# A two-layer attention and expert kernel: the second attention keeps h turned, and the shared expert reads it from there

## The chip, the cores and the metric

The kernel runs on one core of one Trainium2 chip. A time is microseconds (us) on the device from the start to the end of one execution, and the number compared is the median of several executions. PE is TensorE (PEld its weight loads), ACT ScalarE, DVE VectorE, POOL GpSimd, SP the engine that issues most DMAs.

## The reference, cut to what matters

Everything is f32. There are 16 blocks of 128 tokens with 256 features (`D`).

```python
x = x + xattn0(layernorm(x), ctx, ...)      # layer 0: attention, 16 heads
x = x + moe0(layernorm(x), ...)             # 14 experts, hidden 512, top 2
x = x + xattn1(layernorm(x), ctx, ...)      # layer 1: attention, 16 heads
x = x + moe1(layernorm(x), ...)             # layer 1: shared expert and top 2 of 8

def moe1(xf):                               # xf = h = layernorm(x), (2048, 256)
    shared = new_gelu(xf @ Wfc_s + bfc_s) @ Wproj_s + bproj_s      # hidden 1024
    probs = softmax(xf @ Wr)                                       # 8 experts
    p, i = top_k(probs, 2); p = p / sum(p)
    routed = sum over the two chosen experts e of p * (new_gelu(xf @ Wfc[e] + bfc[e]) @ Wproj[e] + bproj[e])
    return shared + routed
```

## The kernel before, in words

The program is a row of stages with a barrier of all engines between them: `attention0`, `route_and_project`, `experts` (layer 0), `attention1`, `shared_expert`, `experts` (layer 1). Inside a stage each engine has a stream written out by hand, and semaphores tie the streams together. A residual tile and a layer-norm tile of all 16 blocks stay in SBUF for the whole program: `c["X"]` and `c["Hn"]`, each 128 partitions x 16 x 256.

TensorE contracts over partitions. A tile h of a block has tokens on its partitions, so it must be turned (features on the partitions) before a product with weights: two transposes of 128x128 on PE into PSUM, and a copy from PSUM to SBUF.

**attention1** is software-pipelined over blocks; the four stages of a block lie in four rounds of the loops over b. POOL's `layer_norm(b)` (L939 to L947) writes h of block b to `c["Hn"][:, b]`. It is the last step of a block before the router: SP's `store_h(b)` (L896) sends it to the DRAM tensor `token_rows`, from which the experts gather rows; PE's `turn_h(b)` (L1056 to L1064) transposes it into PSUM bank `IN`; ACT's `h_out(b)` (L1143 to L1147) copies that to one small tile `hT`; PE's `logits(b)` (L1066) multiplies `hT` by the router's weights, and DVE's `logits_out(b)` copies the 8 logits to `LG`. Before all this, `c["Hn"][:, b]` still holds layer 0's h of the block, which DVE's `combine(b)` adds to the output of layer 0's experts, four rounds before `layer_norm(b)` replaces it.

POOL's round is `normed(b + 2)`, `add_moe(b + 3)`, `layer_norm(b - 1)`, `v_in(b + 1)`. SP's round is eight loads of keys, one load of values, a load of layer 0's expert outputs (`fetch(b + 4)`) and `store_h(b - 5)`; the last five stores follow the loop.

**shared_expert** runs on two tracks. PE, ACT and DVE do the shared expert by blocks n: `turn(n)` transposes `c["Hn"][:, n]` again (L1723), ACT's `in_out(n)` copies it to `xT[n % 2]` (L1766), `up(n)` makes 8 groups f of 2 matmuls (L1732) into four rotating PSUM banks `HB`, ACT's `tile(n)` applies gelu with the bias (L1773), `down(n)` makes 8 matmuls from `hid` into `Y` (L1741), DVE adds `Y` to `X` (L1792). PE's order is `turn(0)`, `turn(1)`, `up(0)`, and then for each n: `up(n + 1)`, `turn(n + 2)`, `down(n)`, and for n from 2 to 9 four small products for the routing tables (L1521). Group f of `up` waits until gelu has emptied the bank that group f - 4 filled. On ACT, before `tile(0)`, there are `in_out(0)`, `in_out(1)`, the exponential of the router (it waits for DVE's `diff`), and an activation that brings in the table of gelu. DVE's `route_slots` computes the routing beside this. SP loads all experts' weights (16 MB). POOL's `gather_first` waits for the routing and for all 16 stores of h, then gathers the rows of the first two expert slots.

**experts** then runs 39 slots of 128 rows; it reuses `c["Hn"]` as its hidden tile.

Of the kernel before, what the change touches and what calls it, by code (L numbers as in the profile page):

```python
# [13 lines left out]
P = 128  # L14
# [36 lines left out]
def build(nc, a, out):  # L51

    with ExitStack() as top:
# [40 lines left out]
        c["x_stored"] = nc.alloc_semaphore("x_stored")  # L94
        c["hn_stored"] = [nc.alloc_semaphore(f"hn_stored{layer}") for layer in range(2)]

# [37 lines left out]
def attention0(nc, sem, alloc, a, c, weights, moe):  # L134

    E = moe.E
    with ExitStack() as stack:
# [87 lines left out]
        def _(sp):  # L225
# [23 lines left out]
            def store_h(b):  # L249
                sp.wait_ge(h_ready, b + 1)  # L250
                sp.dma_start(token_rows(c["hn"], b), c["Hn"][:, b]).then_inc(c["hn_stored"][0], 16)

# [573 lines left out]
def attention1(nc, sem, alloc, a, c, routing, shared, moe):  # L826

    E = moe.E
    with ExitStack() as stack:
# [22 lines left out]
        nm, nma = sb("nm", [P, 1]), sb("nma", [P, 1])  # L852
        hT = sb("hT", [P, DC, P])
        bank = [stack.enter_context(nc.psum_tensor(f"attn1_bank{i}", [P, 512], F32)) for i in range(8)]
# [34 lines left out]
        @block.sync  # L889
        def _(sp):  # L890
            def fetch(b):
                if b >= 4:
                    sp.wait_ge(xadd_ready, b - 3)
                sp.dma_start(y[b % 4][:], token_outputs(c["yg"], b)).then_inc(y_got[b % 4], 16)

            def store_h(b):  # L896
                sp.wait_ge(h_ready, b + 1)
                sp.dma_start(token_rows(c["hn"], b), c["Hn"][:, b]).then_inc(c["hn_stored"][1], 16)

            for b in range(4):  # L900
                fetch(b)
            sp.wait_ge(kzero_ready, 2)
            for i in two:
                sp.wait_ge(c["kv_stored"][i], 16 * (B // 2))
            for b in range(B):
                par = b % 2
                if b >= 2:
                    sp.wait_ge(s_done, b - 1)
                for m in range(8):
                    rows = slice(HD * m, HD * m + HD)  # L910
                    sp.dma_start(kside[par][rows, :, m % 2], c["kv"][b, rows, 0:D].rearrange("p (c s) -> p c s", c=DC)
                                 ).then_inc(k_loaded[par], 16)
                if b >= 2:
                    sp.wait_ge(v_ready, b - 1)
                sp.dma_start(v_sb[par][:], c["kv"][b, :, D:2 * D]).then_inc(v_loaded[par], 16)
                if has(b + 4):
                    fetch(b + 4)
                if has(b - 5):
                    store_h(b - 5)
                if b == 3:  # L920
                    load_shared(sp, a, shared)
            for b in range(B - 5, B):
                store_h(b)

        @block.gpsimd
        def _(pool):
# [12 lines left out]
            def layer_norm(b):  # L939
                pool.wait_ge(mv_ready, b + 1)  # L940
                pool.tensor_scalar(ve[:], mv[b % 2][:, 1:2], EPS, None, ALU.add).then_inc(ve_ready, 1)
                pool.wait_ge(ve_ready, b + 1)
                pool.tensor_tensor(rs[:], ve[:], c["mhalf"][:, 0:1], ALU.pow).then_inc(rs_ready, 1)
                pool.wait_ge(rs_ready, b + 1)
                pool.tensor_scalar(nm[:], mv[b % 2][:, 0:1], rs[:], -1.0, ALU.mult, ALU.mult).then_inc(nm_ready, 1)
                pool.wait_ge(nm_ready, b + 1)
                pool.tensor_scalar(c["Hn"][:, b], c["X"][:, b], rs[:], nm[:], ALU.mult, ALU.add).then_inc(h_ready, 1)  # L947

# [31 lines left out]
        def _(pe):  # L980
# [75 lines left out]
            def turn_h(b):  # L1056
                pe.wait_ge(h_ready, b + 1)
                if has(b + 3):
                    pe.wait_ge(q_ready, b + 4)
                else:  # L1060
                    pe.wait_ge(hT_ready, b)
                for i in range(DC):
                    last = pe.transpose(IN[:, i * P:(i + 1) * P], c["Hn"][:, b, i * P:(i + 1) * P], c["ident"][:])
                last.then_inc(hT_done, 1)  # L1064

            def logits(b):  # L1066
# [5 lines left out]
                for i in range(DC):  # L1072
                    last = pe.matmul(Y[:, 0:E], hT[:, i], wr[:, i], start=(i == 0), stop=(i == DC - 1))
                last.then_inc(lg_done, 1)
# [31 lines left out]
        def _(act):  # L1106
# [36 lines left out]
            def h_out(b):  # L1143
                act.wait_ge(hT_done, b + 1)
                if b >= 1:
                    act.wait_ge(lg_done, b)
                act.activation(hT[:].rearrange("p c t -> p (c t)"), IN[:, 0:D], ACT.Copy).then_inc(hT_ready, 1)  # L1147

# [401 lines left out]
def gather_first(pool, c, routing, moe, weights, made):  # L1550

    pool.wait_ge(made, 4)
    pool.wait_ge(c["hn_stored"][moe.layer], 16 * B)
    for n in range(2):
# [116 lines left out]
def shared_expert(nc, sem, alloc, c, moe, routing, weights, shared, out):  # L1671
# [3 lines left out]
    with ExitStack() as stack:  # L1675
        sb = alloc(stack)
        two = range(2)
        xT = [sb(f"xT{i}", [P, DC, P]) for i in two]
        hid = [sb(f"hid{i}", [P, FC, P]) for i in two]
# [6 lines left out]
                        for k in (r["hot"][0], r["hot"][1], r["tmp"], r["over"])]  # L1686
        bank = [stack.enter_context(nc.psum_tensor(f"shared_bank{i}", [P, 512], F32)) for i in range(8)]
        T, R, HB, Y = bank[0], bank[1], bank[2:6], bank[6:8]
        slots_of = R[:, 2 * B * moe.E:2 * B * moe.E + 2 * S]
# [3 lines left out]
        bias_added = sem("bias_added")  # L1693
        xT_done, xT_ready = sem("xT_done"), sem("xT_ready")
        hid_done, hid_ready = sem("hid_done"), sem("hid_ready")
# [22 lines left out]
        def _(pe):  # L1718
            def turn(n):
                if n >= 1:  # L1720
                    pe.wait_ge(xT_ready, n)
                for i in range(DC):
                    last = pe.transpose(T[:, i * P:(i + 1) * P], c["Hn"][:, n, i * P:(i + 1) * P], c["ident"][:])  # L1723
                last.then_inc(xT_done, 1)

            def up(n):
                pe.wait_ge(xT_ready, n + 1)
                for f in range(FC):
                    if FC * n + f >= 4:
                        pe.wait_ge(hid_ready, FC * n + f - 3)  # L1730
                    for i in range(DC):
                        last = pe.matmul(HB[f % 4][:, 0:P], w1[:, i, f * P:(f + 1) * P], xT[n % 2][:, i],  # L1732
                                         start=(i == 0), stop=(i == DC - 1))
# [9 lines left out]

            turn(0)
            turn(1)
            pe.wait_ge(shared["loaded"], 16 * 3)
            up(0)
            for n in range(N):
                if n + 1 < N:
                    up(n + 1)  # L1750
                if n == 0:
                    route_ranks(pe, c, moe, r, R, both_ready, ranks_done)
                if n + 2 < N:
                    turn(n + 2)
                down(n)
# [5 lines left out]
        def _(act):  # L1761
            def in_out(n):
                act.wait_ge(xT_done, n + 1)
                if n >= 2:
                    act.wait_ge(hid_done, FC * (n - 1))
                act.activation(xT[n % 2][:].rearrange("p c t -> p (c t)"), T[:, 0:D], ACT.Copy).then_inc(xT_ready, 1)  # L1766

            def tile(n):
# [6 lines left out]

            in_out(0)
            in_out(1)
            act.wait_ge(diff_ready, 1)
# [3 lines left out]
            for n in range(1, N):  # L1782
                tile(n)
                if n + 1 < N:
                    in_out(n + 1)

# [236 lines left out]
```

## Time and profile before

| | |
|---|---|
| runs | 989.75, 990.82, 995.11 us (median 990.82) |
| the profiled execution | 990.0 us, span of the records 988.0 us |
| PE busy | 925.1 us (94%) |
| DVE, ACT, POOL busy | 512.6, 500.4, 437.8 us |
| attention1 | 427 to 562 us |
| shared_expert | 563.5 to 690.3 us |
| experts of layer 1 | 691.6 us to the end |

The busy time of PE includes the overlap of matmuls that follow each other, so the time between two starts tells more than a duration. One f32 matmul appears as two records; one transpose as one record. PEclk is the clock that TensorE was granted, as a share of 2.4 GHz: 1.00 or 0.50.

### The profile page before, as it was taken

The page shows a single profiled execution, that of the slowest core. Times are in us where ns is not written, and L with a number is a line of the kernel's source. Part 1 is how long each engine was busy: PE and PEld are TensorE (multiplying, and loading weights), DVE is VectorE, ACT ScalarE, POOL GpSimd, SP SyncE. Part 2 cuts the span into 40 slices and gives each one's busy share as a digit, 9 for nine tenths or more (in the row PEclk, how much of TensorE's full clock was granted, in tenths as well). Part 3 has the DMA queues.
Part 4 walks back from the last instruction along what each step waited for, and adds up shares of the span by engine and source line. Part 5 has one row for each costly group of instructions (what it writes and reads, how often), then busy time and mean ns, then how long its engine had stood idle before and what let it go on. Part 6 is the DMA issues. An engine that isn't in the chain of part 4 may idle for free. (4 is left out here: it accounts for less than half of the span.)

```text
span 988.0 us, 25475 instructions
## 1 busy us (share of the span) xinstructions
PE 925.1 (94%) x7420; PEld 830.2 (84%) x7421; DVE 512.6 (52%) x2151; ACT 500.4 (51%) x1424; POOL 437.8 (44%) x570
## 2 busy tenths in 40 slices
PE   6999999788999999489999799999999999999996
PEld 4788887677999999367888599998899999999996
DVE  3988887653444344269999553310333433333331
ACT  3877777323434334179999343343443433434432
POOL 6788875103555555436564330000334444444433
PEclk9999999899999999879999799999999999999999
DMA  8875653493222222333321199010111111111110
GB/s 264 251 227 178 212 180 109 136 339 123 69 70 73 70 69 69 95 131 104 88 76 45 61 376 330 18 33 22 38 54 54 51 53 50 50 49 53 53 33 1
DMA packets 98858, 107.62 MB, mean 109 GB/s; under 512 B 9891, under 2 KB 84281, under 8 KB 98523
## 3 DMA queue, kind: packets, MB, share of 16 engines
q1 hardware_dynamic: 88448, 81.02, 25.5%
q0 software_dynamic: 9936, 25.32, 8.5%
q8 instruction: 40, 0.66, 0.3%
q10 hardware_dynamic: 394, 0.31, 0.2%
q14 instruction: 40, 0.32, 0.1%
HBM read 86.94 MB, written 21.50 MB: 110 GB/s over the span
## 5 line engine op out<-in xcount | busy, mean ns | idle before, releaser
L1903 PEld LDWEIGHTS experts_bank<-xT,wp 128*128 128x128 f32 x1968 | 235.7, 194 | 8.4 <-issue 4.3
L1903 PE MATMUL experts_bank<-xT,wp 128*128 128x128 f32 x1968 | 236.4, 277 | 3.8 <-DVE wp L1962 3.8
L1945 ACT ACTIVATE Hn<-experts_bank,vecT 128x128 f32<-128x128 f32 x312 | 114.6, 368 | 167.4 <-PE experts_bank L1903 146.3
L1546 POOL DMA_INDIRECT rows<-token_rows,src x84 | 82.7, 984 | 199.1 <-DVE dst L1541 119.7
L1913 PE MATMUL experts_bank<-w,Hn 128*128 x624 | 142.6, 382 | 0.2 <-issue 0.2
L1962 DVE COPY wp<-w 128x1024 f32 x123 | 90.0, 733 | 96.0 <-PE experts_bank L1903 95.1
L1913 PEld LDWEIGHTS experts_bank<-w,Hn 128*128 128x128 f32 x624 | 115.5, 190 | 15.8 <-issue 0.4
L1945 ACT ACTIVATE hid<-experts_bank,vecT 128x128 f32<-128x128 f32 x180 | 66.2, 368 | 101.4 <-PE experts_bank L1903 91.8
L1913 PE MATMUL experts_bank<-w,hid 128*128 x360 | 85.0, 379 | 0.0
L1127 ACT ACTIVATE E<-U,mn 128x128 f32<-128x128 f32 x256 | 79.6, 391 | 3.2 <-DVE mn L1194 3.2
L1856 POOL DMA_INDIRECT out_dram<-yb,dst x39 | 41.1, 1055 | 90.1 <-DVE yb L1985 90.1
L613 ACT ACTIVATE E<-U,mn 128x128 f32<-128x128 f32 x256 | 80.1, 401 | 0.8 <-DVE mn L730 0.8
L1773 ACT ACTIVATE hid<-shared_bank,vecT 128x128 f32<-128x128 f32 x128 | 47.0, 368 | 64.7 <-PE shared_bank L1732 56.9
L1853 POOL DMA_INDIRECT token_outputs<-yb,dst x45 | 51.5, 1144 | 61.4 <-DVE yb L1976 61.4
L311 POOL TENSOR_TENSOR fs<-fs,amb 128x1024 f32<-128x1024 f32 x32 | 75.6, 2368 | 0.5 <-DVE amb L677 0.5
L1982 DVE TENSOR_TENSOR yb<-experts_bank,b 128x256 f32<-128x256 f32 x39 | 16.6, 424 | 110.5 <-PE experts_bank L1913 110.5
L1864 POOL DMA_INDIRECT X<-out_dram,dst x39 | 42.3, 1084 | 65.6 <-DMA out_dram<-yb,dst 62.5
L1913 PEld LDWEIGHTS experts_bank<-w,hid 128*128 128x128 f32 x360 | 65.0, 190 | 7.0
L1194 DVE CUSTOM_DVE_ANT_0 U<-attn_bank,M 128x128 f32<-128x128 f32 x256 | 57.8, 286 | 7.6 <-PE attn_bank L1009 7.5
L1732 PE MATMUL shared_bank<-xT,w_shared 128*128 128x128 f32 x512 | 61.3, 279 | 0.0
L730 DVE CUSTOM_DVE_ANT_0 U<-attn_bank,fs 128x128 f32<-128x128 f32 x256 | 57.4, 285 | 6.1 <-PE attn_bank L454 6.1
L1732 PEld LDWEIGHTS shared_bank<-xT,w_shared 128*128 128x128 f32 x512 | 60.3, 196 | 0.3
(266 smaller groups left out, 1556.7 us busy)
## 6 DMA issues: line engine op xcount, KB each, us to landing
fs<-in_fside_Bx16xSxS_dram SPq DMA_DIRECT2D x32, 512.0 KB, 4.6
w<-in_L_ffn_w_dram SPq DMA_DIRECT2D x28, 512.0 KB, 5.4
w<-in_L_ffn_Wfc_dram SPq DMA_DIRECT2D x8, 1024.0 KB, 13.8
w<-in_L_ffn_Wproj_dram SPq DMA_DIRECT2D x8, 1024.0 KB, 12.6
ctx<-in_ctx_dram SPq DMA_DIRECT2D x32, 128.0 KB, 5.2
token_rows<-Hn SPq DMA_DIRECT2D x32, 128.0 KB, 3.0
keys_values<-WT SPq DMA_DIRECT2D x16, 256.0 KB, 3.9
y<-token_outputs SPq DMA_DIRECT2D x16, 256.0 KB, 3.1
```

What stands on the lines that cost most here:

```text
L311: pool.tensor_tensor(fs[b % 2][:, heads], fs[b % 2][:, heads], bcast(amb[:, b:b + 1], [P, 8, P]), ALU.add).then_inc(bias_ready[half], 1)
L613: last = act.activation(E_[:, h], U[:, h], ACT.Exp, bias=mn[b % 2][:, h:h + 1], scale=-1.0)
L730: last = dve.tensor_tensor_reduce(U[:, h], scores_of(h), fs[b % 2][:, h], -twice, BIG, ALU.add, ALU.min, mn[b % 2][:, h:h + 1])
L1127: last = act.activation(E_[:, h], U[:, h], ACT.Exp, bias=mn[b % 2][:, h:h + 1], scale=-1.0)
L1194: last = dve.tensor_tensor_reduce(U[:, h], scores_of(h), c["M1"][:], -1.0, BIG, ALU.add, ALU.min, mn[b % 2][:, h:h + 1])
L1546: pool.indirect_dma_start(out=weights["rows"][:, n % 2], out_offset=None, in_=c["hn"], in_offset=bass.IndirectOffsetOnAxis(ap=routing["src ...
L1732: last = pe.matmul(HB[f % 4][:, 0:P], w1[:, i, f * P:(f + 1) * P], xT[n % 2][:, i], start=(i == 0), stop=(i == DC - 1))
L1853: pool.indirect_dma_start(out=c["yg"], out_offset=at_rows, in_=yb[n % 2][:], in_offset=None).then_inc(y_stored[n % 2], 16)
L1903: last = pe.matmul(HB[f % 4][:, 0:P], piece[:, i, (f % CF) * P:(f % CF + 1) * P], xT[par][:, i], start=(i == 0), stop=(i == DC - 1))
L1913: last = pe.matmul(Y[par][:, 0:D], hid[par][:, f], weights["w2"][:, bass.ds(e * (FC * D) + f * D, D)], start=(f == 0), stop=(f == FC - 1))
L1945: act.activation(hid[par][:, f], HB[f % 4][:, 0:P], moe.act, bias=bias).then_inc(hid_ready, 1)
L1962: dve.tensor_copy(wp[par if NP == 1 else q][:], of[:, :, q * PIECE:(q + 1) * PIECE]).then_inc(wp_ready, 1)
```

## The change

In attention1, `layer_norm(b)` writes h to one of three row tiles `hrow[b % 3]` in place of `c["Hn"][:, b]`; the store and the transposes read it there. `h_out(b)` copies the turned h to `c["Hn"][:, b]` in place of `hT`, and no longer waits for the router product of the block before. `logits(b)` reads it there. `layer_norm(b)` waits, from b = 3 on, for the transposes and for the store of block b - 3. The stores count on three semaphores. In shared_expert `turn`, `in_out`, `xT` and their semaphores go, `up(n)` reads `c["Hn"][:, n]`, and one PSUM bank fewer is taken. `gather_first` waits for three semaphores in place of one.

```diff
-        hT = sb("hT", [P, DC, P])
+        hrow = [sb(f"hrow{i}", [P, D]) for i in range(3)]
...
             def store_h(b):
                 sp.wait_ge(h_ready, b + 1)
-                sp.dma_start(token_rows(c["hn"], b), c["Hn"][:, b]).then_inc(c["hn_stored"][1], 16)
+                sp.dma_start(token_rows(c["hn"], b), hrow[b % 3][:]).then_inc(c["hn_stored"][1][b % 3], 16)
...
                 pool.wait_ge(nm_ready, b + 1)
-                pool.tensor_scalar(c["Hn"][:, b], c["X"][:, b], rs[:], nm[:], ALU.mult, ALU.add).then_inc(h_ready, 1)
+                if b >= 3:
+                    pool.wait_ge(hT_done, b - 2)
+                    pool.wait_ge(c["hn_stored"][1][b % 3], 16 * (b // 3))
+                pool.tensor_scalar(hrow[b % 3][:], c["X"][:, b], rs[:], nm[:], ALU.mult, ALU.add).then_inc(h_ready, 1)
...
-                    last = pe.transpose(IN[:, i * P:(i + 1) * P], c["Hn"][:, b, i * P:(i + 1) * P], c["ident"][:])
+                    last = pe.transpose(IN[:, i * P:(i + 1) * P], hrow[b % 3][:, i * P:(i + 1) * P], c["ident"][:])
...
-                    last = pe.matmul(Y[:, 0:E], hT[:, i], wr[:, i], start=(i == 0), stop=(i == DC - 1))
+                    last = pe.matmul(Y[:, 0:E], c["Hn"][:, b, i * P:(i + 1) * P], wr[:, i], start=(i == 0), stop=(i == DC - 1))
...
             def h_out(b):
                 act.wait_ge(hT_done, b + 1)
-                if b >= 1:
-                    act.wait_ge(lg_done, b)
-                act.activation(hT[:].rearrange("p c t -> p (c t)"), IN[:, 0:D], ACT.Copy).then_inc(hT_ready, 1)
+                act.activation(c["Hn"][:, b], IN[:, 0:D], ACT.Copy).then_inc(hT_ready, 1)
...
 def gather_first(pool, c, routing, moe, weights, made):
     pool.wait_ge(made, 4)
-    pool.wait_ge(c["hn_stored"][moe.layer], 16 * B)
+    stored = c["hn_stored"][moe.layer]
+    for i, sem in enumerate(stored):
+        pool.wait_ge(sem, 16 * ((B + len(stored) - 1 - i) // len(stored)))
...
@@ shared_expert
-        xT = [sb(f"xT{i}", [P, DC, P]) for i in two]
...
-            def turn(n):
-                if n >= 1:
-                    pe.wait_ge(xT_ready, n)
-                for i in range(DC):
-                    last = pe.transpose(T[:, i * P:(i + 1) * P], c["Hn"][:, n, i * P:(i + 1) * P], c["ident"][:])
-                last.then_inc(xT_done, 1)
-
             def up(n):
-                pe.wait_ge(xT_ready, n + 1)
...
-                        last = pe.matmul(HB[f % 4][:, 0:P], w1[:, i, f * P:(f + 1) * P], xT[n % 2][:, i],
+                        last = pe.matmul(HB[f % 4][:, 0:P], w1[:, i, f * P:(f + 1) * P], c["Hn"][:, n, i * P:(i + 1) * P],
...
-            turn(0)
-            turn(1)
             pe.wait_ge(shared["loaded"], 16 * 3)
             up(0)
             for n in range(N):
...
-                if n + 2 < N:
-                    turn(n + 2)
                 down(n)
...
-            def in_out(n):
-                act.wait_ge(xT_done, n + 1)
-                if n >= 2:
-                    act.wait_ge(hid_done, FC * (n - 1))
-                act.activation(xT[n % 2][:].rearrange("p c t -> p (c t)"), T[:, 0:D], ACT.Copy).then_inc(xT_ready, 1)
...
-            in_out(0)
-            in_out(1)
             act.wait_ge(diff_ready, 1)
...
             for n in range(1, N):
                 tile(n)
-                if n + 1 < N:
-                    in_out(n + 1)
```

## Rows read from the trace of the kernel before

**Rows 1.** Waits between 563 and 700 us (who for whom: total, times, longest)

```profile
DVE X L1792 <- PE shared_bank L1741: 79.3, 15, 6.8
...
ACT hid L1773 <- PE shared_bank L1732: 56.9, 15, 4.4
```

**Rows 2.** A stretch of the shared expert (busy us of each engine, PEclk, DMA share, GB/s)

```profile
613.00:621.00 8.00, 8.00 (x59) 7.59 (x59) 2.91 (x13) 3.08 (x10) 0.00 (x0) 1.00 0.21 73
```

**Rows 3.** TensorE's timeline over one block, n = 1 and 2 (start, us, records)

```profile
585.05 3.73 PE L1732 MATMUL shared_bank<-xT,w_shared 128*128 128x128 f32 x32
588.62 0.38 PE L1723 MATMUL shared_bank<-ident,Hn 128*128 128x128 f32 x2
588.84 3.62 PE L1741 MATMUL shared_bank<-w_shared,hid 128*128 128x256 f32 x16
592.30 0.34 PE L1521 MATMUL shared_bank<-hot,cnt 128*128 128x78 f32 x2
```

**Rows 4.** Timeline of the head of shared_expert, PE, ACT and DVE

```profile
563.58 0.66 PE L1723 MATMUL shared_bank<-ident,Hn 128*128 128x128 f32 x2 [1.42 <-PEq L66]
...
564.71 0.69 PE L1723 MATMUL shared_bank<-ident,Hn 128*128 128x128 f32 x2 [0.47 <-ACT xT L1766]
...
564.80 0.42 DVE L1423 TENSOR_TENSOR diff<-top 128x16 f32<-128x16 f32 x1
...
565.43 0.38 ACT L1766 ACTIVATE xT<-shared_bank 128x256 f32<-128x256 f32 x1 [0.78 <-PE shared_bank L1723]
...
565.72 0.21 ACT L1779 ACTIVATE e<-diff 128x16 f32<-128x16 f32 x1
...
567.35 1.02 ACT L1773 ACTIVATE hid<-shared_bank,vecT 128x128 f32<-128x128 f32 x3
...
569.53 0.70 DVE L1433 TENSOR_TENSOR both<-hot,hot 128x128 f32<-128x128 f32 x1
```

**Rows 5.** TensorE's timeline from 562 us

```profile
565.19 8.66 PE L1732 MATMUL shared_bank<-xT,w_shared 128*128 128x128 f32 x64
573.69 0.39 PE L1399 MATMUL shared_bank<-both,before 128*128 128x128 f32 x2
```

**Rows 6.** Stretches at the heads of shared_expert and experts, PEclk behind POOL

```profile
567.20:568.00 0.80, 0.80 (x6) 0.80 (x6) 0.73 (x4) 0.75 (x5) 0.80 (x3) 0.50 0.98 396
568.00:568.80 0.80, 0.80 (x9) 0.80 (x9) 0.80 (x2) 0.64 (x2) 0.80 (x2) 0.99 1.05 374
...
689.80:694.10 4.30, 0.63 (x4) 0.42 (x4) 2.14 (x5) 0.20 (x1) 1.25 (x2) 1.00 0.10 32
...
694.90:697.30 2.40, 2.40 (x13) 2.40 (x13) 0.00 (x0) 0.99 (x3) 1.01 (x1) 0.50 0.36 97
697.30:698.10 0.80, 0.80 (x8) 0.80 (x7) 0.19 (x1) 0.31 (x2) 0.00 (x0) 0.74 0.10 36
```

**Rows 7.** SP's timeline in attention1: the first store of h

```profile
454.11 0.47 SPq L898 DMA_DIRECT2D token_rows<-Hn  x1
```

**Rows 8.** Landing times of those stores, from the view of L898

```profile
DMA to landing us min/median/max: 1.7/2.5/4.0
```

**Rows 9.** POOL's timeline in attention1: block 3's layer norm, and the next round

```profile
467.51 0.26 POOL L945 TENSOR_SCALAR nm<-mv,rs 128x1 f32<-128x1 f32 x1
467.88 0.56 POOL L947 TENSOR_SCALAR Hn<-X,rs,nm 128x256 f32<-128x256 f32 x1
...
471.00 0.23 POOL L929 TENSOR_SCALAR vea<-mva 128x1 f32<-128x1 f32 x1 [2.22 <-DVE mva L1187]
...
471.99 0.26 POOL L933 TENSOR_SCALAR nma<-mva,rsa 128x1 f32<-128x1 f32 x1
472.36 0.56 POOL L937 TENSOR_SCALAR xn<-X,rsa,nma 128x256 f32<-128x256 f32 x1
```

**Rows 10.** One round of attention1

```profile
470.00:477.80 7.80, 7.78 (x98) 6.35 (x94) 7.66 (x45) 7.54 (x25) 4.68 (x11) 1.00 0.30 88
```

**Rows 11.** Full timeline behind the routing: the gather of the first slot

```profile
651.81 1.13 POOL L1546 DMA_INDIRECT rows<-token_rows,src  x1 [76.18 <-DVE dst L1541]
```

More of the change, by code:

```diff
@@ L94, in build @@
         c["x_stored"] = nc.alloc_semaphore("x_stored")
-        c["hn_stored"] = [nc.alloc_semaphore(f"hn_stored{layer}") for layer in range(2)]
+        c["hn_stored"] = [[nc.alloc_semaphore(f"hn_stored{layer}_{i}") for i in range(n)] for layer, n in ((0, 1), (1, 3))]
         moe0 = Moe(0, 14, 512, a["L0_ffn_w1"], a["L0_ffn_w2"], a["L0_ffn_b2"], ACT.Gelu)
@@ L250, in store_h @@
                 sp.wait_ge(h_ready, b + 1)
-                sp.dma_start(token_rows(c["hn"], b), c["Hn"][:, b]).then_inc(c["hn_stored"][0], 16)
+                sp.dma_start(token_rows(c["hn"], b), c["Hn"][:, b]).then_inc(c["hn_stored"][0][0], 16)
             load_fs(0, 0)
@@ L1686, in shared_expert @@
                         for k in (r["hot"][0], r["hot"][1], r["tmp"], r["over"])]
-        bank = [stack.enter_context(nc.psum_tensor(f"shared_bank{i}", [P, 512], F32)) for i in range(8)]
-        T, R, HB, Y = bank[0], bank[1], bank[2:6], bank[6:8]
+        bank = [stack.enter_context(nc.psum_tensor(f"shared_bank{i}", [P, 512], F32)) for i in range(7)]
+        R, HB, Y = bank[0], bank[1:5], bank[5:7]
         slots_of = R[:, 2 * B * moe.E:2 * B * moe.E + 2 * S]
@@ L1693, in shared_expert @@
         bias_added = sem("bias_added")
-        xT_done, xT_ready = sem("xT_done"), sem("xT_ready")
         hid_done, hid_ready = sem("hid_done"), sem("hid_ready")
```

## The prediction

> **What bounds the kernel now.** I read the page first: PE is busy 94% of the span. Then I asked which waits end in the shared expert [rows 1]. The reader should see who is absent. DVE waits for PE's `down`, ACT waits for PE's `up`, and apart from the first two blocks no row has PE waiting for ACT or DVE. The windows say the same: 8.00 of 8.00 us of PE, ACT 3.1 us, DVE 2.9 us [rows 2]. So in this stage every microsecond taken off PE's stream comes off the stage, as long as nothing else ends later.
>
> Third, the timeline of one block gives prices by starts, which leave the pipelining out [rows 3]. `up` takes from 585.05 to 588.62: 3.57 us for 32 records, 0.1116 us each. The two transposes take from 588.62 to 588.84: 0.22 us. `down` takes 3.46 us. Behind the shared expert comes a barrier, and then the experts, in which PE is again the chain; so a stage that ends earlier moves the end of the kernel.
>
> **The change, part by part.**
>
> *Transposes inside the loop.* Of 16 pairs, 14 (n = 2 to 15) lie between an `up` and a `down` at full clock. 14 x 0.22 = 3.1 us. What would `down` wait for instead? It needs the gelu of block n, which ACT ended while `up(n + 1)` ran: ACT has some 3.5 us of gelu in a block of 7.25 us. So it is nearly all gained. Bounds: 0.19 to 0.22 us a pair, 2.7 to 3.1 us.
>
> A rule of the Trainium skill gives another price. "TensorE: Matmul & The Clock Gate", section Back-to-back issue gap, has about 81 ns for each matmul of 128 columns in a stream of weight loads and matmuls. The row has 0.22 us for two transposes, 110 ns each [rows 3]. By the page 28 of them would be 2.3 us, an estimate, in place of 3.1; where a trace has the duration, it goes into the sum.
>
> *The 14 copies `in_out` on ACT.* At 0.38 us each [rows 4] (one of them stands there) they are 5 us of ACT, all beside PE's work; worth nothing by themselves, since ACT is busy less than half of this stage [rows 2]. If that cover were gone they would be a gain, not a loss.
>
> *The head of the stage.* PE starts the first pair at 563.58, waits for the copy, starts the second at 564.71 [rows 4], and `up(0)` at 565.19 [rows 5]. Without them `up(0)` can start where the first transposes did, near 563.6: SP issues the loads of the shared weights two rounds ahead of the first store of h, which is at 454.11 [rows 7], and h is in place before the barrier. That is 1.6 us earlier. But not all of it can be kept, because group f = 4 of `up(0)` needs a PSUM bank emptied by the first gelu. ACT's road to it is: `diff` ends on DVE at 565.22, then the exponential, the load of gelu's table, then gelu from 567.35, 1.63 us behind the exponential's start [rows 4]. That began at 565.72, held by the second copy (565.43 + 0.38); without the copy it begins at about 565.33, right behind `diff`. So the first gelu moves by 0.4 us only, to about 566.95, and ends at 567.3.
>
> Where was PE before? It ran at half clock, 0.223 us a record, until 568.0 [rows 6]. From 565.19 that is 12.6 records; 16 are needed before f = 4, and the other 3.4 take 0.38 us at full clock: f = 4 began at 568.4. As a cross-check, 12.6 + (573.69 - 568.0) / 0.1116 = 63.6, against the 64 records of [rows 5]. After: 16 records at half clock from 563.6 reach 567.2, ACT's bank is free at about 567.35, so f = 4 begins at 567.4: 1.0 us earlier, if the clock is up by then. If it rises at 568.0 again, 0.6 us more run at half rate and 0.3 us are lost: 0.7 us. I take 0.8. Bounds: 0.7, and 1.6 if ACT's start turns out not to hold PE.
>
> *The router tables.* The first routing product comes on PE at 573.69 [rows 5] and would come a microsecond earlier; the DVE step before it ends at 570.2 [rows 4], so over 2 us of cover stay. The later ones (n = 2 to 9) follow DVE's marks, which begin when `down(n - 1)` ends and are part of DVE's 2.9 us of a stretch of 8 [rows 2], so that they move with PE. The waits of `gather_first` become three in place of one, at 651.8 us [rows 11], 38 us before PE ends the stage at about 689.8: nothing. The expert weights load beside the first blocks; from 613 to 621 us the DMA engines are down to 0.21 [rows 2], 70 us before the experts begin: nothing.
>
> *Attention1: what POOL now waits for.* Block b's layer norm waits for the transposes and the store of block b - 3. The store of block 0 is issued at 454.11 [rows 7] and stores land within 1.7 to 4.0 us [rows 8], by 458.1 at the latest; block 3's layer norm runs at 467.88 [rows 9]. That is 9.8 us of slack, and all blocks repeat it with the round of 7.8 us; in the tail the stores are issued as soon as h is ready and the layer norms lie further apart. PE transposed block b - 3 more than a round earlier. So no stall, only the handling of two more waits. A neighbour prices it: `normed` has one wait more between L933 and L937 than `layer_norm` between L945 and L947; both gaps are 0.11 us (472.25 to 472.36, 467.77 to 467.88), alike to the 0.01 us of the view [rows 9]. Twice 0.01 us at most, on an engine that then stands idle 2.22 us for DVE [rows 9]. Queued behind it on POOL is `v_in`, for which SP and PE wait; 0.02 us does not reach them. Only the last layer norm lies on the path to the barrier: 0.02 us lost.
>
> *Attention1: the rest.* The store, transposes and copy have the sizes and engines they had. `h_out` waits for one semaphore less, that of the product of the block before, which was over before; between 0 and 0.03 us a round. ACT is busy 7.54 of 7.80 us in a round and DVE 7.66 [rows 10], so 0 to 0.4 us over 16 blocks could be gained. I take 0.
>
> *Head of the last stage.* PE stands nearly idle from 689.8 to 694.1, then its clock is 0.50 till about 697.7 [rows 6]: about 3.3 us at half rate, some 1.6 us lost. Everything here moves earlier together and I take no change. But when the clock falls and rises depends on more than this code: bounds 1.6 us gained (it does not fall) and 1.7 us lost (it stays low twice as long).
>
> Where the clock turns is also what the Trainium skill speaks of: "TensorE: Matmul & The Clock Gate", Part 1, says that the clock monitor runs freely and does not start over with the kernel, so that the point of the turn differs from run to run. Both turns above are one execution's [rows 6]; by the page either bound may come, and the middle stays.
>
> *Sum.* 3.1 + 0.8 + 0 = 3.9 us. The profiled execution took 990.0 us, span 988.0, the median is 990.82, 0.8 us above; the same is taken off. 990.82 - 3.9 = 986.9 us, 0.4% less.
>
> **Rivals.**
>
> *B, more than the sum.* The head gives 1.6 (ACT does not hold), the attention rounds 0.4, and the clock at the experts' head does not fall, 1.6: 3.1 + 1.6 + 0.4 + 1.6 = 6.7 us, 984.1. For it: PE's idle time before the experts is broken by a burst of 0.63 us [rows 6]. Against it: three favours at once; two of them would give about 5.5, 985.3.
>
> *C, the clock eats part.* The clock at a head stays low for one more stretch like that of [rows 6]: 3.9 - 1.7 = 2.2 us, 988.6; at both heads 0.5 us, 990.3. For it: f = 4 of `up(0)` now waits for ACT, so PE pauses where it ran through before. Against: the pause is 0.2 us.
>
> *D, the other side: the ring of three row tiles.* SP's store of block b - 3 sits in SP's queue behind eight key loads and three waits. If it landed after 13.8 us in place of 4.0, POOL would stop in `layer_norm`, `v_in` and the next `normed` would come late, PE's `bring` and `outputs` behind them. Past 9.8 us of slack and 2.2 us of POOL's idle time each microsecond costs one a block. To be slower than before it must cost over 3.9 us, 0.3 us in each of 13 blocks; slower by 0.5% takes 0.7 us: 990.82 + 5 = 996. Against it: the longest landing of 16 was 4.0 us [rows 8].
>
> *E, the change does not do what it says* (PE's stream has gaps of another cause where the transposes were, so that the period stays 7.25 us). Then only the head is left, 990.0. Against it: [rows 2] show no gap.
>
> **Chances.** A (the sum, 985.8 to 987.8) 0.58; B 0.24; C 0.12; D 0.03; E 0.03. A measurement of this kernel can tell about 0.5%, 5 us, from no change, and the forecast is just short of that. B lies beyond it, and a little of A's spread (0.03): faster 0.27; D: slower 0.03; same 0.70. The range takes in most of B and C: 984.3 to 989.8.
>
> **What would show it.** In the trace after: no L1723 and L1766 rows; the distance between two `up` starts in a block without routing products 7.03 us in place of 7.25; the first `up` near 563.6 and then a short pause before its ninth matmul, ended by ACT; gelu from about 567.0; the store of h and the layer norm as far apart as before and no idle time of POOL for DMA; the stage 3.9 us shorter. Wrong: a wait of POOL for `token_rows`, a round of attention1 over 7.8 us, or a clock at 0.50 for longer than 4.5 us after 563.6.

## The result, and the profile after

The changed kernel takes 986.15 us (median of 20 runs, 984.65 to 991.29) against 990.49 us before (20 runs): ratio 0.9957, 95% interval 0.9943 to 0.9970. That is 4.3 us less (3.0 to 5.6 by the interval); 3.9 us were forecast. The profiled execution has a span of 984.7 us.

The page of the changed kernel: ACT is busy 5.6 us less than before and PE 2.5 us less; PE is the bound as before.

```profile
span 984.7 us, 25364 instructions
...
PE 922.6 (94%) x7388; PEld 827.9 (84%) x7389; DVE 512.1 (52%) x2151; ACT 494.8 (50%) x1408; POOL 437.2 (44%) x570
```

TensorE's timeline of the shared expert, head and the blocks n = 1 and 2 (start, us, records), for [rows 3 to 5]:

```profile
564.62 9.41 PE L1726 MATMUL shared_bank<-Hn,w_shared 128*128 128x128 f32 x64 [1.43 <-PEq L66]
573.87 0.39 PE L1401 MATMUL shared_bank<-both,before 128*128 128x128 f32 x2
...
584.79 3.73 PE L1726 MATMUL shared_bank<-Hn,w_shared 128*128 128x128 f32 x32
588.37 3.62 PE L1735 MATMUL shared_bank<-w_shared,hid 128*128 128x256 f32 x16
591.82 0.34 PE L1523 MATMUL shared_bank<-hot,cnt 128*128 128x78 f32 x2
```

The reader should take two differences. The block: 584.79 to 591.82 is 7.03 us; before it was 585.05 to 592.30, 7.25 us [rows 3]. `down` starts where the transposes did and nothing waits. The head: from PE's first record of the stage to the first routing product it is 573.87 - 564.62 = 9.25 us; before 573.69 - 563.58 = 10.11 us [rows 4, 5]. Part of this second difference is the clock, which rose 3.9 us into the stage here and 4.4 us before; the experiment on the head takes the two apart.

The same head on the full timeline. The weight load at 568.34 is that of f = 4, the first that waits for ACT:

```profile
565.84 0.42 DVE L1425 TENSOR_TENSOR diff<-top 128x16 f32<-128x16 f32 x1
...
566.30 0.22 ACT L1761 ACTIVATE e<-diff 128x16 f32<-128x16 f32 x1 [4.18 <-DVE diff L1425]
566.53 1.28 ACT L1762 ACT_TABLE_LOAD   x1
...
567.93 6.50 ACT L1757 ACTIVATE hid<-shared_bank,vecT 128x128 f32<-128x128 f32 x16
568.34 5.50 PEld L1726 LDWEIGHTS shared_bank<-Hn,w_shared 128*128 128x128 f32 x48 [0.27 <-ACT hid L1757]
```

From the stage's start, the first gelu comes at 3.31 us; before at 3.77 us [rows 4].

The stage itself, to the end of the last `down`: 122.28 us (564.62 to 679.83 + 7.07) against 126.20 us (563.58 to 689.78). Of the 3.3 us between the two spans, then, 3.92 came from this stage. The rest is no part of the change: the records of attention1 begin 1.20 us later (419.85 against 418.65), in front of which both kernels run the same instructions; attention1 takes 144.77 against 144.93 us; and the experts of layer 1, from the last `down` to the end, 297.8 against 298.2 us.

Attention1 in the changed kernel, POOL's timeline, for [rows 9]:

```profile
469.77 0.26 POOL L946 TENSOR_SCALAR nm<-mv,rs 128x1 f32<-128x1 f32 x1
470.13 0.56 POOL L951 TENSOR_SCALAR hrow<-X,rs,nm 128x256 f32<-128x256 f32 x1
473.27 0.23 POOL L930 TENSOR_SCALAR vea<-mva 128x1 f32<-128x1 f32 x1 [2.24 <-DVE mva L1189]
```

The gap between L946 and L951, in which the two new waits lie, is 0.10 us (470.03 to 470.13); it was 0.11. POOL still stands idle 2.24 us for DVE right after. No row has POOL waiting for a store.

### The profile page after: what moved, and what is told of

Read it like the earlier page. It is cut to its first block and busy times, and to the rows that moved or that the text cites. A ratio compares the mean times of both kernels' runs of the same rounds, so it can differ in the third digit from the quotient of the medians.

```text
span 984.7 us, 25364 instructions
## 1 busy us (share of the span) xinstructions
PE 922.6 (94%) x7388; PEld 827.9 (84%) x7389; DVE 512.1 (52%) x2151; ACT 494.8 (50%) x1408; POOL 437.2 (44%) x570
## 5 line engine op out<-in xcount | busy, mean ns | idle before, releaser
L1726 PE MATMUL shared_bank<-Hn,w_shared 128*128 128x128 f32 x512 | 62.1, 281 | 1.4 <-PEq L66 1.4
L1726 PEld LDWEIGHTS shared_bank<-Hn,w_shared 128*128 128x128 f32 x512 | 60.6, 196 | 2.1 <-issue 1.5
```

## The experiments

One table for what follows, all from the timelines of PE. Attention1 runs from its first record to the first of the shared expert; the head from there to the first routing product; the rest from there to the end of the last `down`. "Clock up" is when PEclk went from 0.50 to 1.00, from the first record of the shared expert.

| kernel | attention1 | head | rest of the stage | clock up | ratio to before (95%) |
|---|---|---|---|---|---|
| before | 144.93 | 10.11 | 116.09 | 4.44 | 1 |
| changed | 144.77 | 9.25 | 113.03 | 3.89 | 0.9957 (0.9943 to 0.9970) |
| a_again (changed, control) | 145.04 | 9.55 | 113.03 | 4.50 | 0.9964 (0.9944 to 0.9983) |
| a_turns1 | 144.83 | 9.25 | 116.09 | 3.88 | 0.9983 (0.9966 to 1.0000) |
| a_turns4 | 145.10 | 9.60 | 125.26 | 4.60 | 1.0111 (1.0076 to 1.0147) |
| a_copies4 | 144.85 | 9.47 | 113.03 | 4.34 | 0.9962 (0.9943 to 0.9981) |
| a_head | 145.10 | 10.17 | 113.03 | 4.56 | 0.9964 (0.9945 to 0.9983) |
| a_attn_before | 145.01 | 9.56 | 113.04 | 4.53 | 0.9957 (0.9940 to 0.9974) |
| a_ring2 | 145.02 | 9.54 | 113.04 | 4.49 | 0.9959 (0.9938 to 0.9980) |
| v_order | 145.29 | 9.67 | 113.03 | 4.75 | 0.9930 (0.9904 to 0.9955) |
| v_order_warm | 144.76 | 9.19 | 113.04 | 3.53 | 0.9898 (0.9874 to 0.9923) |
| v_order_warm_again | 145.15 | 10.14 | 113.03 | 5.75 | 0.9920 (0.9895 to 0.9945) |
| v_tail_warm | 144.27 | 9.20 | 113.04 | 3.79 | 0.9896 (0.9870 to 0.9922) |

The intervals are 1.3 to 3.6 us wide to either side, so the small terms must be read from the traces. The column of the rest of the stage repeats to 0.01 us, which makes it a scale.

**Transposes put back, four pairs and one.**

```diff
+                if n + 2 < N:
+                    for _ in range(4):              # a_turns1: range(1)
+                        for i in range(DC):
+                            pe.transpose(T[:, i * P:(i + 1) * P], c["Hn"][:, n + 2, i * P:(i + 1) * P], c["ident"][:])
                 down(n)
```

> The changed kernel with four pairs of transposes of h between up(n + 1) and down(n), for n = 0 to 13, into a spare PSUM bank that nobody reads: 112 transposes and no copy. It leaves out nothing. Theory 1 (what left the loop is time of PE's stream, 0.22 us a pair): a block grows by 0.88 us against the changed kernel, the stage by 12.3 us; against the kernel before, 12.3 - 4.3 = 8.0 us more, ratio about 1.008, and the distance between two starts of up in a block without routing products is 7.03 + 0.88 = 7.91 us. Theory 2 (the pair filled time that PE would have lost anyway, or the gain came from ACT's copies): a block grows by clearly less than 0.88 us, and the ratio stays at or under 1.000.

Measured: 1001.23 us, ratio 1.0111. PE's timeline of one block:

```profile
582.45 1.04 PE L1748 MATMUL shared_bank<-ident,Hn 128*128 128x128 f32 x8
583.33 3.62 PE L1735 MATMUL shared_bank<-w_shared,hid 128*128 128x256 f32 x16
586.78 3.73 PE L1726 MATMUL shared_bank<-Hn,w_shared 128*128 128x128 f32 x32
590.35 1.04 PE L1748 MATMUL shared_bank<-ident,Hn 128*128 128x128 f32 x8
```

582.45 to 590.35 is 7.90 us, and the rest of the stage grew by 12.23 us: 0.218 us a pair, 109 ns a transpose. Theory 1 holds and theory 2 falls: nothing of a pair is hidden. The ratio lies above the 1.008 of the sum, which is at the edge of the interval; most of what lies between them is not in this stage. Of the 2.4 us by which it exceeds the sum (10.4 us over the kernel before, 8.0 expected), its trace shows 0.35 in the head, against the changed kernel's, and 1.0 in the first 64 records of the last stage (9.85 against 8.85 us), where PEclk was 0.50 from 702.2 to 709.1 us, 6.8 us long, in place of 691.4 to 694.8 in the changed kernel. The rest, with four runs, stays open.

> The changed kernel with one pair of transposes of h put back between up(n + 1) and down(n), for n = 0 to 13, into a spare bank and without a copy. It leaves out nothing. Theory 1 (0.22 us a pair): 3.1 us more than the control beside it, ratio to the kernel before 0.999. Theory 2 (a single pair, unlike four, partly fills a gap): less than 2 us.

Measured: 989.56 us, control on the same chip 987.45: 2.1 us more, too near to the interval to tell 3.1 from less than 2. The trace tells: the rest of the stage went from 113.03 to 116.09, the very number of the kernel before. A single pair costs 3.06 / 14 = 0.219 us, as each of four does: theory 1.

> The changed kernel itself, as the control beside the next two on the same chip. Expected: ratio 0.996 to the kernel before, stage of the shared expert 122.3 to 122.6 us from PE's first record to the end of its last down.

Measured: 987.45 us, ratio 0.9964; stage 122.58 us.

**Copies put back.**

```diff
             for n in range(1, N):
                 tile(n)
+                if n + 1 < N:
+                    for k in range(4):
+                        if n > 1 or k >= 2:
+                            act.wait_ge(copied, 4 * (n - 1) + k - 1)
+                        act.activation(xT[k % 2][:].rearrange("p c t -> p (c t)"), c["Hn"][:, n + 1], ACT.Copy
+                                       ).then_inc(copied, 1)
```

> The changed kernel with four copies of 128x256 on ACT after each gelu tile n = 1 to 14, where one in_out copy was before: 56 copies, some 20 us of ACT, no transposes. It leaves out nothing. Theory 1 (ACT has room): the block stays at 7.03 us, the time at the changed kernel's, ratio to the kernel before 0.996. Theory 2 (the copies were what cost, 0.22 us each): 56 x 0.22 = 12 us more than the changed kernel, ratio about 1.008.

Measured: 987.65 us, ratio 0.9962. The stretch from 613 to 621 us (busy us of PE, PEld, DVE, ACT, POOL, then PEclk, DMA share, GB/s):

```profile
613.00:621.00 8.00, 8.00 (x60) 7.59 (x59) 2.91 (x13) 4.23 (x13) 0.00 (x0) 1.00 0.47 174
```

ACT has 4.23 us of work in place of 3.1 [rows 2] and the rest of the stage is 113.03 us still. The copies were free; theory 2 falls. (These copies read SBUF, where `in_out` read a PSUM bank and waited for PE. In a_turns1 the transposes alone, without a copy, bring back all of the 3.06 us.)

**The head put back.**

```diff
+            for n in two:
+                if n == 1:
+                    pe.wait_ge(xT_ready, 1)
+                for i in range(DC):
+                    last = pe.transpose(T[:, i * P:(i + 1) * P], c["Hn"][:, n, i * P:(i + 1) * P], c["ident"][:])
+                last.then_inc(xT_done, 1)
             pe.wait_ge(shared["loaded"], 16 * 3)
             up(0)
...
+            for n in two:
+                act.wait_ge(xT_done, n + 1)
+                act.activation(xT[n][:].rearrange("p c t -> p (c t)"), T[:, 0:D], ACT.Copy).then_inc(xT_ready, 1)
             act.wait_ge(diff_ready, 1)
```

> The changed kernel with only the head of the shared expert put back: two pairs of transposes, the wait of the second for the copy of the first, two copies on ACT ahead of the exponential. It leaves out nothing. Theory 1: the head is worth 0.7 to 1.0 us, so the stage starts up(0) 1.6 us after its first transposes, and gets 0.8 us longer than the changed kernel's 122.3 us (from PE's first record to the end of its last down); ratio to the kernel before about 0.9965. Theory 2 (ACT's start did not hold PE): 1.6 us, a stage of 123.9 us, ratio 0.9973.

Measured: 987.40 us, ratio 0.9964, the same as the control's; the interval can't see 0.8 us. The timeline of PE shows `up(0)` 1.61 us behind the first transposes, as before:

```profile
564.29 0.66 PE L1744 MATMUL shared_bank<-ident,Hn 128*128 128x128 f32 x2 [1.43 <-PEq L66]
565.42 0.69 PE L1744 MATMUL shared_bank<-ident,Hn 128*128 128x128 f32 x2 [0.47 <-ACT xT L1770]
565.90 8.71 PE L1728 MATMUL shared_bank<-Hn,w_shared 128*128 128x128 f32 x64
574.46 0.39 PE L1401 MATMUL shared_bank<-both,before 128*128 128x128 f32 x2
```

The stage is 123.20 us, 0.92 longer than the changed kernel's and 0.62 longer than the control's; 1.6 us (theory 2) falls. Over all traces the head is 10.11 and 10.17 us with the transposes in it, and 9.19 to 10.14 us in the eleven kernels without. The column "clock up" orders the eleven. Up at 3.9 us or sooner: 9.19 to 9.25 us. Up at 4.34 to 4.60: 9.47 to 9.60. Up at 4.75: 9.67. Up at 5.75: 10.14. So past 3.7 us, when the first gelu lets PE go on, each us of the low clock costs half a us; before it the clock hardly matters, since PE waits for gelu either way.

The two kernels with the head in place had the clock up at 4.44 and 4.56 us. Set beside the five without it at 4.34 to 4.60 (mean 9.54), the head is worth 10.14 - 9.54 = 0.60 us. The pair of traces shows 0.86 because the clock rose 0.55 us sooner in the changed kernel's. That is the execution's doing and not the change's: the control, the same kernel, had it up at 4.50, and the two executions of the kernel v_order_warm at 3.53 and 5.75. The changed kernel's clock and its control's:

```profile
566.50:568.50 2.00, 2.00 (x10) 1.73 (x9) 1.97 (x30) 1.97 (x6) 2.00 (x4) 0.50 1.00 401
568.50:569.50 1.00, 1.00 (x9) 1.00 (x10) 0.97 (x2) 0.91 (x4) 1.00 (x2) 1.00 1.02 382
...
568.50:569.50 1.00, 1.00 (x5) 0.76 (x4) 0.93 (x7) 0.96 (x4) 1.00 (x3) 0.50 0.99 399
569.50:570.50 1.00, 1.00 (x11) 1.00 (x10) 1.00 (x2) 0.58 (x2) 1.00 (x2) 0.99 1.07 374
```

And the longest head without transposes, v_order_warm_again:

```profile
564.80:566.80 2.00, 1.95 (x9) 1.98 (x10) 1.91 (x23) 0.25 (x2) 1.98 (x9) 0.50 0.43 49
...
568.80:569.80 1.00, 1.00 (x5) 1.00 (x6) 0.96 (x2) 0.49 (x2) 1.00 (x2) 0.50 1.00 366
569.80:570.80 1.00, 1.00 (x7) 1.00 (x7) 0.96 (x3) 0.48 (x2) 1.00 (x3) 0.60 1.10 386
```

There PEclk is 0.50 until some 5.8 us into the stage.

**Attention1 as before, with the new shared expert.** `attention1` is the function of the kernel before, and the semaphores of the stores are one again.

> The attention1 of the kernel before (h in rows, hT) with the shared expert of the changed kernel. The shared expert then multiplies h that is not turned: this kernel does another product of the same shapes. It isolates what attention1 gives or costs. Theory 1 (the three row tiles and their waits cost nothing and win nothing): the changed kernel's time, ratio 0.996 to the kernel before, rounds of attention1 of 7.78 us in both. Theory 2 (the ring costs something that the shared expert's gain hides, say 0.05 us a round): 0.8 us less than the changed kernel, rounds shorter than 7.78. Theory 3 (the dropped wait of h_out wins): longer rounds than in the changed kernel.

Measured: 986.63 us, ratio 0.9957, the changed kernel's own. Ten rounds of attention1, between two starts of `scores`, take 78.14 us before, 78.12 in the changed kernel and 78.13 here; the whole of attention1 is 144.93, 144.77 and 145.01 us, and lies between 144.76 and 145.29 us in every kernel of the table but the last. The whole hides two effects of the clock, of a us each: from the first record to the first router product it is 32.86 us before and 33.92 in the changed kernel, and the tail makes up for it. The router product of block 12, from which the tail is measured to the shared expert, in the kernel before, the changed kernel and a_attn_before:

```profile
544.76 0.51 PE L1073 MATMUL attn_bank<-gT,hT 128*128 128x8 f32 x4
...
546.99 0.51 PE L1077 MATMUL attn_bank<-gT,Hn 128*128 128x8 f32 x4
...
546.97 0.51 PE L1073 MATMUL attn_bank<-gT,hT 128*128 128x8 f32 x4
```

That is 18.82 us before (to 563.58), 17.63 in the changed kernel (to 564.62), where PEclk fell at 561.7 in place of 554.4, and 18.81 in a_attn_before (to 565.78). The control and a_ring2, with the new attention1 and a fall of the clock as early in the tail as before, take 18.82 us too. So at a like clock old and new agree to 0.01 us. Theory 1: it gives and costs nothing.

**Two row tiles in place of three.**

```diff
...
-                if b >= 3:
-                    pool.wait_ge(hT_done, b - 2)
-                    pool.wait_ge(c["hn_stored"][1][b % 3], 16 * (b // 3))
+                if b >= 2:
+                    pool.wait_ge(hT_done, b - 1)
+                    pool.wait_ge(c["hn_stored"][1][b % 2], 16 * (b // 2))
...
```

> The changed kernel with two row tiles in place of three: layer_norm(b) waits for the transposes and the store of block b - 2, issued 6.0 us before it in the kernel before. It leaves out nothing. Theory 1 (a store lands within 4.0 us): the wait stays covered by 2 us, no idle time of POOL for the store, rounds of attention1 of 7.78 us, the changed kernel's time, ratio to the kernel before 0.996. Theory D (the ring's wait costs): POOL stops for token_rows in every round, and the more so with the ring shorter by one; rounds over 7.8 us, ratio over 0.998.

Measured: 987.20 us, ratio 0.9959. The view of the stores in that kernel:

```profile
L899 SPq DMA_DIRECT2D token_rows<-hrow x16: 319/438/467, 456.1 to 562.0; - x16
...
DMA to landing us min/median/max: 1.7/2.6/4.0
```

Ten rounds take 78.14 us, and POOL's only waits in attention1 are for DVE. Even one tile less costs nothing; a store lands in 4 us at most. Rival D falls.

**Three versions that go further, one of them run twice.** In the changed kernel PE starts the experts with two turns and then waits 1.7 us for DVE, which copies two turned tiles before it copies the first piece of the weights:

```profile
688.74 0.63 PE L1868 MATMUL experts_bank<-ident,rows 128*128 128x128 f32 x4 [1.84 <-PEq L66]
691.07 9.01 PE L1883 MATMUL experts_bank<-xT,wp 128*128 128x128 f32 x64 [1.70 <-DVE wp L1942]
699.92 0.38 PE L1868 MATMUL experts_bank<-ident,rows 128*128 128x128 f32 x2
```

```diff
-            def bring_w1(n, par):
+            def bring_w1(n, par, pieces=None):
...
-                for q in range(NP):
+                for q in range(NP) if pieces is None else pieces:
...
-            in_out(0, 0)
-            in_out(1, 1)
             dve.wait_ge(weights["loaded"], 32 * E)
             dve.wait_ge(weights["b2_loaded"], 16)
-            bring_w1(0, 0)
+            bring_w1(0, 0, [0])
+            in_out(0, 0)
+            if NP > 1:
+                bring_w1(0, 0, range(1, NP))
+            in_out(1, 1)
             bring_w1(1, 1)
...
             turn(1, 1, 0)
+            for _ in range(8):                      # v_order_warm and v_tail_warm
+                pe.transpose(Y[1][:, 0:P], c["ident"][:], c["ident"][:])
...
+            def fill(b, n):                         # v_tail_warm alone, in attention1
+                if b > B:
+                    for i in range(n):
+                        pe.transpose(TE[:, (i % 4) * P:(i % 4 + 1) * P], c["ident"][:], c["ident"][:])
...
                 if has(b):
                     scores(b)
+                fill(b, 6 if b == B + 1 else 12)
...
```

> The changed kernel with another order on DVE at the start of both expert stages: the first piece of w1 is copied before the turned rows, and these before the second piece. It leaves out nothing. Theory 1 (PE's first up waits for DVE's chain of two xT copies, a value load and the copy of w1, 1.7 us idle in the changed kernel): PE starts the first up some 0.8 us earlier after its transposes, in each of the two stages; 1.6 us less than the changed kernel, ratio to the kernel before 0.994. Theory 2 (the wait has another cause, such as the value load): the start does not move, ratio 0.996.

Measured: 985.48 us, ratio 0.9930. The head of the last stage:

```profile
694.70 0.63 PE L1868 MATMUL experts_bank<-ident,rows 128*128 128x128 f32 x4 [1.84 <-PEq L66]
696.66 7.38 PE L1883 MATMUL experts_bank<-xT,wp 128*128 128x128 f32 x64 [1.32 <-DVE xT L1934]
703.88 0.38 PE L1868 MATMUL experts_bank<-ident,rows 128*128 128x128 f32 x2
```

PE starts `up` 1.96 us after its transposes in place of 2.33: 0.37 us, less than the 0.8 expected. But the 64 records then take 7.22 us in place of 8.85: PEclk stays at 1.00 through the head, where the changed kernel had a mean of 0.56 from 691.0 to 694.4 us. Together 2.0 us (9.18 against 11.18 from the first transposes to the third turn). In layer 0 the clock was low all the same: from its first transposes to the third turn it took 8.53 us, and the nine kernels with DVE's old order take 7.6 to 8.6 us. So the first theory's 1.6 us came in another form and in one stage.

One thing on these traces. The profiled execution of v_order took 990.36 us, the slowest of its seven, and that of v_order_warm 987.50, also the slowest of seven and 5.6 us over its median. In both, `route_and_project` begins on PE at 190.5 us or later, against 185.3 to 187.5 us in the nine kernels above them in the table, and no instruction in front of it differs. They are therefore read within a stage alone, and whether other executions of v_order look the same in the last stage is not shown.

> v_order with eight transposes of the identity on PE behind the two turns at the start of both expert stages, into a bank that the first down overwrites. It leaves out nothing. Theory 1 (the clock falls at 694.4 us in the kernel before since PE stood idle for most of 4.3 us; filling 0.9 us of that keeps it): PEclk 1.00 at the start of the experts and up to 1.6 us less than v_order in a stage. Theory 2 (the barrier's gap before the first transposes is enough to lower it): the same dip, and v_order's time within 0.3 us.

Measured: 981.91 us, ratio 0.9898. In the last stage the head is 9.18 us as in v_order: there the fillers add nothing. In layer 0 it is 239.26 to 246.13, 6.87 us, and 5.86 us in the second run below, against 7.60 and 7.86 in the changed kernel and its control (8.5 us in five others of the old order). The second run's rows:

```profile
236.92 0.63 PE L1868 MATMUL experts_bank<-ident,rows 128*128 128x128 f32 x4 [2.03 <-PEq L66]
237.39 1.04 PE L1907 MATMUL experts_bank<-ident 128*128 128x128 f32 x8
239.13 3.81 PE L1883 MATMUL experts_bank<-xT,wp 128*128 128x128 f32 x32 [0.71 <-DVE xT L1936]
242.78 0.38 PE L1868 MATMUL experts_bank<-ident,rows 128*128 128x128 f32 x2
```

For the last stage the test says nothing of theory 1, since v_order's clock did not fall there either. In layer 0 theory 1 holds in part: in v_order_warm PEclk still fell, from 240.2 to 243.6 us, where v_order's was low from 240.4 to 247.2; in the second run it did not fall at all. The medians lie 3.6 us apart, of which the two traces show 1.7 in that head; the rest stays open.

> The best version once more, beside the control: DVE's order and eight transposes of the identity at the start of both expert stages. It leaves out nothing. Expected from its first run: 4 to 6 us less than the control, ratio to the kernel before 0.990.

Measured: 984.50 us, ratio 0.9920; the control beside it 987.45. 3.0 us less than the control, short of the 4 to 6 that were expected, and the fastest of its group of three. Against the control's trace its last stage's head is 2.0 us shorter and that of layer 0 2.0 us (7.86 to 5.86); its head of the shared expert is 0.6 us longer, by the clock.

> v_order_warm with transposes of the identity also in the last two rounds of PE's stream in attention1 (12 in the first, 18 in the second), into a bank that is free by then. It leaves out nothing. Theory 1 (the clock falls to 0.50 in the tail of attention1 because PE waits there for DVE and POOL, and up(0) of the shared expert pays for it): PEclk 1.00 at the head of the shared expert, up(0) then held by ACT alone, whose first gelu ends 3.3 us behind the start of the stage; some 1 to 2 us less than v_order_warm. Theory 2 (the fillers delay the last steps by more than the clock gives): the attention's end 1 us later and no gain.

Measured: 981.66 us, ratio 0.9896, not to be told from v_order_warm. Windows of PE from the tail of attention1 on:

```profile
558.00:560.00 2.00, 1.38 (x13) 1.16 (x11) 0.00 (x0) 0.38 (x1) 0.63 (x2) 1.00 0.18 65
560.00:561.70 1.70, 0.31 (x3) 0.21 (x2) 0.17 (x1) 0.00 (x0) 0.00 (x0) 1.00 0.00 1
561.70:563.70 2.00, 1.97 (x11) 2.00 (x12) 1.93 (x23) 0.26 (x2) 1.99 (x9) 0.60 0.47 59
563.70:565.70 2.00, 1.69 (x9) 1.40 (x9) 1.97 (x28) 1.99 (x5) 2.00 (x4) 0.54 1.01 401
```

The fillers keep the clock at 1.00 through attention1's tail. From the router product of block 12 on it takes 17.2 us, against 17.75 in v_order_warm, whose clock happened to fall late, and 18.8 where it falls early. But the barrier follows, in which PE has nothing to do, and the clock falls inside `up(0)`, at 562.1 us. Head 9.20 us, the same as v_order_warm's 9.19. Neither theory as I put it: the tail gained, the head nothing. And the head could not have given 1 to 2 us: gelu holds PE until 3.7 us whatever the clock does, so that 9.2 us is about the least, 0.35 under the mean of 9.54 of the five traces with the clock up at 4.34 to 4.60.

## Why the prediction was right, point by point

- *Transposes in the loop, 3.1 us.* Measured 3.06 us in the pair of traces (116.09 to 113.03) and 0.218 us a pair with four of them. Right. The Trainium skill's figure ("TensorE: Matmul & The Clock Gate", Back-to-back issue gap), some 81 ns a matmul of 128 columns, would have given 2.3 us; the runs show 109 ns for an f32 transpose and its load, and the measurement decides.
- *Copies on ACT, nothing.* Right; four times as many cost nothing.
- *Head, 0.8 us (0.7 to 1.6).* The mechanism was right: PE's ninth matmul waits 0.27 us for a gelu that came 0.46 us earlier against the stage's start (0.4 forecast). The 0.86 us of the pair of traces flatters the size. With the clock up at a like moment the head is worth 0.60 us, where the prediction's own sum for that case, the clock rising at 568.0 again, had 0.7; the lower bound was 0.1 us too high. The other 0.27 us came from a clock that rose 0.55 us sooner in that execution, which is luck. The reverse happens too, which is rival C at one head: up at 5.75 us in v_order_warm_again, past the 4.5 us that the prediction named as a sign of being wrong. The control stood just at it with 4.50.
- *The ring, 0.02 us.* Right, and with more slack than the argument needed: two tiles are as good as three. That the gap before the layer norm did not widen at all shows the extra waits to be free here.
- *Attention1's dropped wait, 0 (0 to 0.4).* Nothing, by the rounds and by the tail at a like clock.
- *Router tables, gather, weights, nothing.* Right: in the changed kernel's shared expert PE waits for the barrier and once for gelu, and for nobody else.
- *Head of the last stage, no change.* 0.4 us less in the pair of traces, and the clock dipped in both. The favour that rival B counted on did not come with this change; it came, 1.6 us of it, in the traces of v_order and of the versions built on it.
- *Rival E.* It falls: the period of a block went to 7.03 us.
- *Sum.* 3.9 us forecast, 3.92 us in the stage by the pair of traces, 4.3 us between the medians. That the first two meet within 0.02 us is luck: at a like clock the stage gives 3.06 + 0.60 = 3.66 us, and the control's trace 126.20 - 122.58 = 3.62, with 3.6 us between the medians of its group. The interval can't tell 3.66 from 3.9; the term that makes up most of it, 3.06 of 3.1, is sure.

## What to carry to other kernels

Read the cost of an instruction on the bound engine from the starts of its neighbours, times its count, and check first which engine nobody waits for: what that engine loses is worth nothing, what the other loses is worth all. When the first work of a stage starts earlier, look for the next release it needs (here a bank that gelu must empty), since that bounds the gain. And at each barrier look at the order of the first few instructions: where DVE fed PE 0.37 us earlier behind one, the head was 2.0 us shorter in four traces out of four, most of it by a clock that did not fall; the cause of that is not shown. Before two traces of a stage are subtracted, see that the clock rose and fell at the same places in both.

## What the runs showed of the hardware that was not expected

The same instructions at the head of the shared expert took 9.19 to 10.14 us in eleven traces, by when PEclk rose from 0.50 (3.5 to 5.8 us into the stage). The Trainium skill ("TensorE: Matmul & The Clock Gate", Part 1) says that the point of the turn differs from run to run, and these traces agree. The starts of attention1 in the nine kernels that are alike up to there lie between 418.6 and 420.8 us. At the last stage's head it was nearly one of two values. In the kernels with DVE's old order the first 64 records of `up` took 8.85 us (in a_turns4 9.85), with PEclk down to 0.50 in them, where PE had stood idle for about 1.84 and 1.70 us (1.9 in two of them) around 0.63 us of transposes; in v_order, with 1.84 and 1.32 us, and in its three relatives with fillers they took 7.22 us at 1.00. That the shorter wait is the cause is argued from these traces and not shown; v_order has one of them, of its slowest execution, and nothing else was varied to settle it.
